# Preparing a long convolution during the expert tiles: the transfers are issued at other tiles

## The edit

Every transfer stays, with its size and layout; the tile at which SyncE issues it is another, and two waits move with them. No slot between two weight loads has more than one large transfer.

| transfer | tile before | tile after |
|---|---|---|
| second half of w_rows, 1 MB | 20 | 18 |
| v_rows[0], 1 MB | 20 | 21 |
| k_rows, o_rows, 32 KB each | 20 | 23 |
| turn_direct, 4 of 1 MB | 24, 28, 32, 36 | 25, 34, 38, 42 |
| load_direct, 4 of 1 MB | 26, 30, 34, 38 | 27, 36, 40, 44 |
| load_out, 4 of 512 KB | 25, 29, 33, 37 | 28, 35, 41, 45 |
| load_carry(0), 4 of 256 KB | 41, 42, 43, 44 | 29, 39, 43, 46 |
| w_rows first half; v_rows[1]; v_rows[2] | 12; 31; 50 | the same |

```diff
-                if t == 20:
+                if t == 18:
                     sp.wait_ge(s("v_step"), 2 * half)
                     store_w(half).then_inc(s("w_stored1"), 16)
+                if t == 21:
                     sp.dma_start(v_rows[0], vw[0:NK, half:P, 1:]).then_inc(s("v_stored0"), 16)
+                if t == 23:
                     sp.wait_ge(s("kk_done"), P // 8)
                     sp.dma_start(k_rows[:, P:2 * P], kk[NK:P, :]).then_inc(s("k_stored"), 16)
                     sp.dma_start(o_rows[:, KD:KD + P], kk[0:NK, :]).then_inc(s("k_stored"), 16)
-                if t == 24:
+                if t == 25:
                     sp.wait_ge(s("p1_stored"), 16)
                     sp.wait_ge(s("k_stored"), 16 * 4)
                     sp.wait_ge(s("v_stored0"), 16)
-                if 24 <= t < 40 and t % 4 == 0:
-                    turn_direct((t - 24) // 4)
-                if 26 <= t < 42 and t % 4 == 2:
-                    load_direct((t - 26) // 4)
-                if t in (25, 29):
-                    load_out(0, (t - 25) * 4)
-                if t in (33, 37):
-                    load_out(1, (t - 33) * 4)
+                if t in (25, 34, 38, 42):
+                    turn_direct((25, 34, 38, 42).index(t))
+                if t in (27, 36, 40, 44):
+                    load_direct((27, 36, 40, 44).index(t))
+                if t in (28, 35, 41, 45):
+                    i = (28, 35, 41, 45).index(t)
+                    load_out(i // 2, i % 2 * (PAIRS // 2))
+                if t in (29, 39, 43, 46):
+                    i = (29, 39, 43, 46).index(t)
+                    load_carry(0, i // 2, i % 2 * (PAIRS // 2))
                 if t == 31:
                     sp.wait_ge(s("v_step"), 4 * half)
                     sp.dma_start(v_rows[1], vw[0:NK, half:P, 1:]).then_inc(s("v_stored1"), 16)
-                if 41 <= t < 45:
-                    load_carry(0, (t - 41) // 2, (t - 41) % 2 * (PAIRS // 2))
```

## What the kernel has to compute

```python
x = _layernorm(x + _L0_attn_ref(x, ...))        # selective state space model
x = _layernorm(x + _L0_ffn_ref(x, ...))         # mixture of experts: 8 experts, top 2
x = _layernorm(x + _L1_attn_ref(x, a, b, c))    # long convolution over 1024 steps
x = _layernorm(x + _L1_ffn_ref(x, ...))         # gated FFN with blockwise FP4 rounding

# experts: D = 256, H = 1024; w1 (8, 256, 1024), w2 (8, 1024, 256)
h = relu(einsum('nd,edh->neh', x, w1) + b1)
y = einsum('neh,eho->neo', h, w2) + b2
out = einsum('ne,neo->no', dense_gate, y)

# long convolution: 64 kernels k of 1024 taps, each of powers of a companion matrix
A = shift.at[:, :, -1].add(a / sum(abs(a)))     # 64 x (64 x 64)
k = einsum('hnl,hn->hl', [b, A b, A A b, ...], c)
y = irfft(rfft(u, 2048) * rfft(k, 2048)[None], 2048)[..., :1024]
```

## Where the time went without the edit

| | |
|---|---|
| time | 1044.29 us, median of 3 runs (1044.19 to 1046.8) |
| profiled execution | 1047.55 us, span 1045.4 us |
| granted TensorE clock, mean | 0.947 |
| PE busy | 934.8 us (89%) |
| DVE, ACT, POOL busy | 627.8, 426.5, 470.7 us (60%, 41%, 45%) |
| chain of waits | PE 79%, DVE 9%, DMA 4%, SyncE's queue 2% |
| PE, expert `up` (L1091) and `down` (L1101) | 271.1 and 257.0 us busy |
| DMA | 148.33 MB, mean 142 GB/s |
| issue to landing, 1 MB each | turn_direct 10.0 us; v_rows store 12.5 us |

### Its profile

How to read it: one execution, slowest core, us unless ns; L and a number is a source line. 1 busy time by engine, 2 the same in 40 slices (tenths; PEclk the granted TensorE clock), 3 DMA queues, 4 the chain that set the end, 5 groups by cost and what they waited for, 6 DMA issues and landing times.

```text
span 1045.4 us, 21401 instructions
## 1 busy us (share of the span) xinstructions
PE 934.8 (89%) x5858; PEld 775.6 (74%) x5859; DVE 627.8 (60%) x1819; ACT 426.5 (41%) x1144; POOL 470.7 (45%) x623
## 2 busy tenths in 40 slices
PE   6574699999889989999999999639689999999996
PEld 4121689999889989999999999539556666666664
DVE  6977724555535445454114545351588899999985
ACT  7754634434333434443444434363223333333322
POOL 1022034434333334443344343240258888888873
PEclk9866799999989999999999999969899999999999
DMA  5059746585778999766887765460000000000000
GB/s 178 7 187 360 225 159 188 167 239 170 189 218 271 281 262 284 208 197 200 225 260 212 212 200 152 114 146 3 1 1 14 17 15 15 15 15 15 15 15 25
DMA packets 126027, 148.33 MB, mean 142 GB/s; under 512 B 52561, under 2 KB 104605, under 8 KB 125345
## 3 DMA queue, kind: packets, MB, share of 16 engines
q1 hardware_dynamic: 111288, 128.67, 38.9%
q0 software_dynamic: 13680, 19.05, 9.4%
q10 hardware_dynamic: 1016, 0.14, 0.1%
HBM read 120.19 MB, written 31.84 MB: 145 GB/s over the span
## 4 chain that ended last, share of the span: by engine, by line
PE 79%; DVE 9%; DMA 4%; ACT 2%; SPq 2%; issue 2%; POOL 1%; ACTq 0%; DVEq 0%; POOLq 0%
PE bank L1091 23%; PE bank L1101 21%; PE bank L1256 14%; PE bank L1294 8%; DMA W<-in_L_ffn_w 3%; PE bank L1268 2%; DVE W L1352 2%; PE bank L1070 2%; PE bank L1200 1%; PE bank L1189 1%; PE bank L1120 1%; DVE stats L1447 1%; SPq L404 1%; PE bank L1179 1%; PE bank L1208 1%
## 5 line engine op out<-in xcount | busy, mean ns | idle before, releaser
L1091 PEld LDWEIGHTS bank<-X,W 128*128 128x128 f32 x2272 | 269.9, 195 | 17.1 <-issue 12.7
L1091 PE MATMUL bank<-X,W 128*128 128x128 f32 x2272 | 271.1, 279 | 11.8 <-DMA W<-in_L_ffn_w 10.7
L1101 PE MATMUL bank<-W,X 128*128 x1136 | 257.0, 379 | 0.7 <-DVE X L1587 0.7
L530 POOL DMA_INDIRECT x_rows<-X,scatter_ids x71 | 114.5, 1612 | 265.3 <-DMA x_rows<-X,scatter_ids 102.6
L1101 PEld LDWEIGHTS bank<-W,X 128*128 128x128 f32 x1136 | 210.3, 190 | 26.8 <-issue 1.1
L791 ACT ACTIVATE X<-bank,b1T 128x128 f32<-128x128 f32 x568 | 161.7, 368 | 101.9 <-PE bank L1091 101.0
L1587 DVE TENSOR_TENSOR X<-bank,X 128x256 f32<-128x256 f32 x71 | 30.1, 424 | 274.3 <-PE bank L1101 261.0
L1256 PE MATMUL bank<-W 128*128 128x352 f32 x512 | 160.0, 466 | 0.9 <-ACT W L852 0.9
L1576 DVE SCALAR_TENSOR_TENSOR W<-kac,W 128x64 f32<-128x64 f32 x511 | 146.1, 286 | 16.5
L1256 PEld LDWEIGHTS bank<-W 128*128 128x128 f32 x512 | 96.4, 193 | 50.4 <-issue 2.5
L804 ACT ACTIVATE X<-X 128x256 f32<-128x256 f32 x71 | 36.1, 509 | 210.8 <-DVE X L1587 210.8
(11 more groups left out here) (249 smaller groups left out, 1090.3 us busy)
## 6 DMA issues: line engine op xcount, KB each, us to landing
W<-in_L_ffn_w SPq DMA_DIRECT2D x79, 1024.0 KB, 12.0
x_rows<-X SPq DMA_DIRECT2D x16, 512.0 KB, 8.4
X<-in_L_attn_x SPq DMA_DIRECT2D x8, 512.0 KB, 8.8
t_rows<-k_rows SPq DMA_DIRECT2D x4, 1024.0 KB, 10.0
R<-t_rows SPq DMA_DIRECT2D x4, 1024.0 KB
X<-x_rows SPq DMA_DIRECT2D x8, 512.0 KB, 7.6
out<-X SPq DMA_DIRECT2D x32, 128.0 KB, 1.7
v_rows<-W SPq DMA_DIRECT2D x3, 1024.0 KB, 12.5
```

The costliest lines, as they stand in the source:

```text
L530: pool.indirect_dma_start(out=x2_rows, in_=y_out[k], in_offset=None, compute_op=ALU.add, out_offset=bass.IndirectOffsetOnAxis(ap=scatter_i ...
L1091: last = nc.tensor.matmul(bank(2 + 2 * k + hb)[:, P * q:P * q + P], w1_cur[k][:, kt, (4 * hb + q) * P:(4 * hb + q + 1) * P], xgT[k][:, kt, ...
L1101: last = nc.tensor.matmul(bank(6)[:, 0:D], hT[k][:, q, :], W2[:, bass.ds(e * (HT * D) + q * D, D)], start=(q == 0), stop=(q == HT - 1))
```

## A guess before measuring

The prediction took TensorE to bound the expert stage: 7.4 + 2.6 + 3.0 + 1.9 = 14.9 us of gain, less 2.2 us allowed, nets 12.7 us, so 1044.3 - 12.7 = 1031.6 us, within 1029 to 1036.5.

## On the chip

The kernel now needs 1.1% less time.

The kernel takes 1033.08 us (median of 6 runs, 1032.18 to 1035.91) against 1045.32 us before, measured beside it (median of 6, 1042.47 to 1047.2). The ratio is 0.989, with a 95% interval of 0.9868 to 0.9912. The profiled execution has a span of 1030.5 us, 14.9 us less than the 1045.4 before. The medians differ by 12.2 us: the profiled execution before was one of its longer ones.

A forecast was written before the change was run, and what follows sets the result against it.

The forecast's parts named there:

- What bounds the stage: Expert stage: TensorE is the bound, one tile takes 7.24 us; only its waits for w1, 10.7 us over 71 tiles, can be won.
- The mechanism at tile 20: Tile 20: issuing v_rows[0] takes 10.23 us, so tile 21's weight load is issued late; 7.4 us wait plus 2.6 us slower `up`.
- The second event: Tile 33: `up` starts 3.0 us late after load_direct, v_rows[1] and turn_direct at tiles 30 to 32; 3.0 + 1.9 us to gain.
- The allowance: Stores v_rows[0] and v_rows[1], now alone, cost 0.6 us each, denser slots 1 us; together 2.2 us off the gain.
- The threat from tiles 38 to 46: Transfers in every slot build backlog, each of three groups costing 4.9 us: about 1046 us, gain gone; chance of slower 0.03.

## Looking back

### Why the prediction was right, and where its reason was wrong

**The main cause.** Two stores of 1 MB, w_rows and v_rows[0] (vectors for the long convolution), stood between the same two loads of w1 on SyncE's queue, so the weight load of tile 21 had both ahead of it. TensorE stood still for 7.3 us and ran the next `up` in 6.17 instead of 3.57 us. Moving the one line that stores v_rows[0] from tile 20 to 21, with nothing else changed, took the kernel from 1044.62 to 1033.22 us, ratio 0.9894 (0.987 to 0.9917). The whole change gave 0.989 (0.9868 to 0.9912).

**What bounds the stage: right.** The prediction had TensorE as the bound of the expert stage and only its waits for weights as what can be won. After the change none of these waits is left, and the shorter stage reaches the end in full: the spans of the two profiled executions differ by 14.9 us, and the waits with the slow matmuls behind them add up to 15.4. The medians, over more executions, differ by 12.2 us, where the prediction said 12.7.

**The mechanism at tile 20: wrong step.** The prediction said that the load of tile 21 came late because issuing v_rows[0] takes 10.23 us and so the load itself is issued only after 284.96. With the two small stores of 32 KB moved away from tile 20 the load was issued 9 us earlier, at 277.13, and landed at 290.8 against 291.0; the wait was 6.64 us. With v_rows[0] alone moved behind the load, SyncE's next issue was held 9.26 us all the same, the load went out at 277.85 and there was no wait at that tile. What counts is what is ahead of the load in the queue. Where it stood behind v_rows[0], it landed about 5 us after that store did, however early it was issued: v_rows[0] landed at 267.07 + 18.8 = 285.9 before and at 267.49 + 18.2 = 285.7 with the small stores gone. The size of the term came out right, since both readings end at the same landing: 10.0 us were set for this event, and moving v_rows[0] alone gave 11.4 (8.7 to 13.6).

The Trainium skill, "DMA: Bandwidth & Descriptors", section "Queues, rings and completion order", says that on each DMA engine descriptors are consumed in ring order. The trace agrees: a load issued 9 us earlier, behind the same two stores, landed within 0.2 us of the same time. The same page, section "Specifications", names 512 B as the least transfer for the line rate. The trace agrees in direction: with runs of 16 KB instead of 256 B the store of v_rows[0] landed after 15.7 instead of 18.8 us, and 5.04 us of TensorE's 7.28 stayed.

**The second event: a term too large for the median.** The prediction added 3.0 + 1.9 us for the load of tile 33, where a load of operators, v_rows[1] and a turn follow each other. With the turns and operator loads moved alone, that wait was gone, but the median moved by 0.4 us, ratio 0.9992 (0.9979 to 1.0005). The row came from a profiled execution of 1047.55 us, when runs of the kernel before reach down to 1041.95. Of six kernels with the old places from tile 24 on, each profiled once, the load of tile 33 is late by 3.05, 1.7, 1.8 and 0.4 us in four and not at all in two. A late load in one trace had been priced as if every execution had it; that it comes and goes between executions of one kernel fits these numbers, but no kernel was profiled twice.

**The allowance: not needed.** The 2.2 us set aside for single stores and denser slots are not in the trace after: no wait for weights is left. The threat from tiles 38 to 46, a transfer in every slot, did not come: TensorE waits for no weight load there, and the issues of those tiles are 0.37 to 0.61 us each. The overpriced second event and this unneeded allowance partly cancel, so that 1031.6 us came out near the measured 1033.08 is in part luck.

**What stays open.** Why the load of tile 33 is late in some profiles only was not tried. What the new places from tile 24 on are worth is open too: moved alone they gave 0.4 us, but the moves at tile 20 alone gave 5.7 us (5.3 to 12.0) where the whole change gave 12.2, with two of five runs near 1032 us and three near 1038. In the profile of one of the latter, TensorE lost 1.7 us to the load of tile 33 and 1.8 us to VectorE, which was waiting for scatters of earlier results to land. An estimate made between the runs, that a store takes 7.2 us of the queue and a load 5.3, overstated the wait behind a single store (0.90 us measured, 3 to 5 expected), so that sum does not hold for these transfers; how far they overlap was not measured. The change's other moves in the group of tile 20, those of w_rows and of the taps, were not shown to add anything to the one line.

### What to carry to other kernels

Where a queue feeds an engine just in time, look at what stands ahead of each critical load in that queue: here two large stores in front of it cost 7.3 us of wait, and the same stores with the load between them 0.9. A long issue in the chain of waits need not be the price; compare when the load lands, not when it is issued. Before a wait from one trace goes into a sum, look whether the spread of the run times says that every execution has it.

### What the runs showed of the hardware that was not expected

In these traces an issue on SyncE's queue was held by what stood just ahead of it and not by its own size: right behind w_rows, 1 MB in 4096 runs of 256 B, a 1 MB store was held 8.5 to 10.2 us, the same bytes in 64 long runs 9.16, and a store of 32 KB 9.26. With three weight loads and 22 us between it and w_rows, v_rows[0] was issued in 0.54 us. Behind v_rows[0] in 4096 runs the store of 32 KB was held 5.81 us, behind the same bytes in 64 runs 0.60; so the number of runs ahead seems to count, which was not tested further.

These long waits cost more than their length. In the kernel before, TensorE stood still from about 284 us to 291.27, and the granted clock of the stretch behind it was 0.50 and then 0.68, that is at first the lower level of 1.2 GHz, before it was 1.00 again (stretch; us, PE busy, PEld, DVE, ACT, POOL, then the granted clock, DMA share and GB/s):

```profile
291.30:294.00 2.70, 2.70 (x13) 2.70 (x14) 0.00 (x0) 0.00 (x0) 0.09 (x1) 0.50 1.08 323
294.00:297.40 3.40, 3.40 (x23) 3.40 (x23) 0.00 (x0) 1.14 (x4) 0.00 (x0) 0.68 0.14 45
297.40:301.00 3.60, 3.60 (x20) 3.19 (x19) 0.00 (x0) 1.40 (x5) 0.00 (x0) 1.00 0.65 199
```

With v_rows[0] moved by one tile, the clock stayed at 1.00 behind the wait of 0.90 us:

```profile
291.90:294.00 2.10, 2.09 (x18) 2.09 (x19) 1.89 (x7) 0.34 (x1) 0.00 (x0) 1.00 1.09 346
```
